# Casts of integer weights in 24 transfers, one per token tile, and squares, norm products and normalising of the middle stage placed later in the program order

## The chip, the cores and the metric

The kernel runs on all eight cores of one Trainium2 chip. Each core works on two of the sixteen sequences and shares nothing with the others, so every core executes the same program on other data. A core has the matrix engine (PE in the profile, with its weight loads as PEld), VectorE (DVE), ScalarE (ACT), GpSimd (POOL) and SyncE (SP), and 16 DMA engines that all transfers share. The time is the device time of the slowest core in microseconds (us).

## The reference

Two layers, each of an attention and a feed-forward part, with a layer norm before and after each part and a residual. Shapes: 16 sequences of 2048 tokens, width 1024.

```python
x = x + ln(attn0(ln(x)))     # Q, K, V = x@W + b; S = tril(Q K^T)/32; softmax(S) V   (one head of 1024)
x = x + ln(ffn0(ln(x)))      # xr, xk = mixes of x with the token before; sigmoid(xr Wr^T) * (relu(xk Wk^T)^2 Wv^T)
x = x + ln(attn1(ln(x)))     # h + gelu(softmax(Q K^T / 8) V) Wpost   (16 heads of 64)
x = x + ln(ffn1(ln(x)))      # (silu(x Wg^T) * (x Wu^T)) Wd^T, Wg, Wu, Wd int32 * 1/127, hidden 3072
```

## The kernel before

The program has three stages, written one after the other; each engine executes its own instructions strictly in the order in which Python wrote them.

The **first stage** (`phase_a1`) does the first attention. It runs over 32 token tiles of 128 tokens (`tile_step(T)`, 16 per sequence). A tile step prepares the tile eight ahead (`prep(T + 8)`: normalise and transpose it into `a_h0a` or `a_h0b`), multiplies scores (L473), takes the softmax, multiplies values (L517), chunks of the next group's queries (L417), and normalises and adds the result to x, stored as `s_x`. SP issues the loads `r_xa` (the tile to be normalised, a ring of three buffers) and `r_xt` (the same tile again for the residual, a ring of four) and the store, in program order, so that a wait of one holds the next. After tile 1 the program calls `weight_casts()`: twelve transfers on POOL's queue, each 4 chunks of an int32 weight matrix, 2 MB in and 1 MB of bfloat16 out, from HBM to HBM. Their result (`s_wg`, `s_wu`) is read only in the third stage, from 1474 us on.

The **middle stage** (`PhaseA2`) does the first feed-forward part and the projections of the second attention over 8 groups of 512 tokens. For group G it runs four `f_tile` (products with `b_fr`, then with `b_fv`, 16 matmuls each, 128x512), then for the next group four `keys` (16 matmuls with `b_fk`, ACT takes relu into a buffer `b_t`, DVE squares it into `b_ka`, L764), four `v_tile` (`b_wv`), four `qk` for the queries (`b_wq`) and four for the keys (`b_wk`). A `qk` call evicts its two banks into a buffer `b_t` (ACT for queries; DVE, L863, for keys), squares it into a second `b_t` (DVE, L859, for queries; ACT for keys), and later multiplies the squares with ones on PE (`norms`, L879, into the one bank `p_n`), from which DVE takes a maximum every second pair (L886). There are four `b_t` buffers. DVE also mixes each group's tokens with their predecessors (`mix`, L689 and L691, into `b_xk` and `b_xr`, eight pieces each).

Both stages normalise through `Rings.turn`: statistics on DVE (L141 to L144), a root on POOL (L151 to L160), a scaled copy on ACT into one of two buffers `r_h`, a transpose of eight 128x128 matmuls on PE (L209) into the one bank `p_t`, and a copy out of it on DVE (L213).

The **third stage** (`PhaseB`) interleaves the second attention with the second feed-forward part.

What sets the order around the change is a queue of postponed work in `Build`. `B.after(us, fn)` enters a function with a due time, the program's own clock `B.now` plus `us`; `B.tick(us)` advances that clock by the matmul time just written (8 matmuls count `8 * U` = 1.76) and writes whatever has come due, earliest first. So these numbers are no delays on the chip: they decide behind which matmuls, and ahead of which other instructions of its engine, a step is written. `B.until(table, key)` writes postponed work until an entry exists.

Of the kernel before, what the change touches and what calls it, by code (L numbers as in the profile page):

```python
# [10 lines left out]
ALU = mybir.AluOpType  # L11
# [206 lines left out]
class Rings:  # L218
# [43 lines left out]
    def turn(self, norm, src, ready, dst, dst_free, lag, then, used):  # L262

        B = self.B
        j, sc, bi, t = norm.run(src, ready)

        def apply():
            n = self.h_n
            self.h_n += 1
            h = self.h[n % 2]  # L270
            B.ACT.wait(t, B.until(self.h_done, n - 2) if n >= 2 else None)
            B.ACT.wait(*ready)
            ta = norm.done[j] = B.act(h[:], src[:], AF.Identity, scale=sc, bias=bi)
            used(ta, sc, bi, j, t)

            def flip():
                self.h_done[n], td = transpose_tile(B, h, B.p_t[:], dst, [ta], self.pt_free, dst_free())
                self.pt_free = td
                then(td)

            B.after(1.6, flip)

        B.after(lag, apply)


def phase_a1(B, W, SCR, R, A2):
# [276 lines left out]
    for T in range(32):  # L563
        tile_step(T)
        if T == 15:
            A2.load("f0_wkT", [t_sc[15]])
            A2.load("f0_wvT", [t_sc[15]])
        if T == 1:
            B.weight_casts()
        if T == 27:  # L570
            A2.load("f0_wrT", [B.g_done])
            A2.mix(0, "k", 0.0)
        if T == 28:
            A2.xr_free = t_sc[27]
            A2.mix(0, "r", 0.0)
# [6 lines left out]
class PhaseA2:  # L582
# [66 lines left out]
    def prep1(self, G, ti):  # L649
        B, R = self.B, self.R  # L650
        v = B.nc.vector
        T = 4 * G + ti
        n = 32 + T
        R.load_xa(n)
        dst = self.hx3[:, :, 8 + ti * 128: 8 + (ti + 1) * 128]

        def carry():
            if ti == 0:
                if G:
                    B.DVE.wait(B.until(self.mixr, G - 1), self.mixk[G - 1])  # L660
                if G % 4 == 0:
                    B.DVE.inc(v.memset(self.hx3[:, :, 7:8], 0.0))
                else:
                    B.DVE.inc(v.tensor_copy(self.hx3[:, :, 7:8], self.hx3[:, :, 519:520]))
                self.carry = B.DVE.tok()
            return [self.carry]

        def used(ta, sc, bi, j, t):
            R.xa_done[n] = ta
            R.load_xa(n + 3)  # L670

        R.turn(self.pre, R.xa[n % 3], [R.xa_tok[n]], dst, carry, 3.6, lambda t: self.tr1.__setitem__(T, t), used)

    def mix(self, G, which, gap):

# [79 lines left out]
    def keys(self, G, p):  # L755
        B = self.B
        i, bank, t = self.two("f0_wkT", self.xk, [B.until(self.mixk, G)], True, p)
        self.k_pe[(G, 2 * p + 1)] = t
        k = self.t2_take()
        B.ACT.wait(t, *self.t2_free[k])  # L760
        ta = B.act(self.t2[k][:], bank, AF.Relu)
        self.pair_free[i] = [ta]
        B.DVE.wait(ta, self.kv_pe[4 * G - 1])
        t = B.DVE.inc(B.nc.vector.tensor_tensor(self.ka[:, 2 * p * TG:(2 * p + 2) * TG], self.t2[k][:],  # L764
                                                self.t2[k][:], op=ALU.mult))
        self.t2_free[k] = [t]
        self.ka_tok[(G, 2 * p)] = self.ka_tok[(G, 2 * p + 1)] = t
        B.tick(8 * U)

    def f_tile(self, G, ti):  # L770
# [9 lines left out]
        t_th = B.act(self.th[:], bank, AF.Tanh, scale=0.5)  # L780
        self.pair_free[i] = [t_th]
        B.tick(8 * U)
        i, bank, t = self.two("f0_wvT", self.ka, [self.ka_tok[(G, oc)] for oc in range(8)], False, ti)
        self.kv_pe[T] = t
        ko, o, t_of = R.take_o()
        B.DVE.wait(t, t_th, t_of)
# [20 lines left out]
    def prep2(self, T, n, tp):  # L807
# [7 lines left out]
        def used(ta, sc, bi, j, t):  # L815
# [6 lines left out]
                B.nc.sync.dma_start(out=self.SCR["x2"][s, i * 128:(i + 1) * 128, :], in_=x[:]))  # L822
            R.load_xt(n + 4)

        R.turn(self.pre2, x, [tp], dst, lambda: [self.qk_pe] if G else [], 3.6,
               lambda t: self.tr2.__setitem__(T, t), used)

    def v_tile(self, G, ti):
# [15 lines left out]
    def qk(self, G, is_q, p):  # L844
# [10 lines left out]
        if is_q:  # L855
            B.ACT.wait(t, *self.t2_free[k1])
            te = B.act(q[:], bank, AF.Identity)
            B.DVE.wait(te, *self.t2_free[k2])
            ts = B.DVE.inc(v.tensor_tensor(sq[:], q[:], q[:], op=ALU.mult))  # L859
            out = self.SCR["q"][s, g, 2 * p: 2 * p + 2].rearrange("c p t -> p c t")  # L860
        else:
            B.DVE.wait(t, *self.t2_free[k1])
            te = B.DVE.inc(v.tensor_scalar(q[:], bank, 0.125, None, op0=ALU.mult))  # L863
            B.ACT.wait(te, *self.t2_free[k2])
            ts = B.act(sq[:], q[:], AF.Square)
            out = self.SCR["k"][s, 2 * p: 2 * p + 2].rearrange("c p t -> p c t")[:, :, g * TG:(g + 1) * TG]
        self.pair_free[i] = [te]
        B.SP.wait(te)
        td = B.slot(f"dQs{k1}").dma(nc.sync.dma_start(out=out, in_=q[:].rearrange("p (c t) -> p c t", t=TG)))
        self.t2_free[k1] = [td, ts]  # L870
        B.kvq_tok[(s, is_q, g, p)] = td

        def norms():
            B.PE.wait(ts)
            if p % 2 == 0:
                B.PE.wait(self.pn_free)
            for h in range(2):
# [8 lines left out]
                self.pn_free = self.qk_red[(G, is_q, p)] = B.DVE.inc(v.tensor_reduce(  # L886
                    self.nq[:, col: col + 1], B.p_n[:], axis=AX.X, op=ALU.max))

        B.after(3.0, norms)
        B.tick(8 * U)  # L890

    def bound(self, s):
# [504 lines left out]
def build_program():  # L1397
# [21 lines left out]
    B.negm_tok = {}  # L1419
    B.x1_tok = {}  # L1420

    def weight_casts():
        sl = B.slot("dCast")
        for hc in range(0, HC, 4):
            for nm in ("wg", "wu"):
                B.cast_tok = sl.dma(nc.gpsimd.dma_start(out=SCR[nm][hc:hc + 4], in_=W["f1_" + nm][hc:hc + 4]))

    B.weight_casts = weight_casts
    consts(B)
# [46 lines left out]
```

How the kernel before makes its waits and increments, by code:

```python
    def wait(self, *toks):  # L38
        for t in toks:
            if t is None:
                continue
            src, val = t
            if val > self.seen.get(src.name, 0):
                self.e.wait_ge(src.sem, val)
                self.seen[src.name] = val
# [1 line left out]
    def inc(self, ins):  # L47
        ins.then_inc(self.sem, 1)
        self.n += 1
        return (self, self.n)
# [1 line left out]
    def dma(self, ins):  # L52
        ins.then_inc(self.sem, 16)
        self.n += 16
        return (self, self.n)
```

## Time and profile before

| | us |
|---|---|
| median of three runs | 3606.54 |
| lowest of the three | 3601.89 |
| the profiled execution | 3593.33 |
| its span on the slowest core (core 6) | 3592.2 |
| its fastest core | 3572.2 |
| PE busy in it | 3137.9 (87%) |
| DVE, ACT, POOL busy | 1515.1, 1854.1, 637.1 |

Busy is the time in which an engine executed something. PE is busy for most of the span, so the question in each stretch is what fills the rest: each idle stretch of PE in the timeline is followed by the name of the engine and tile that ended it, in brackets. The stages take about 0 to 510 us, 510 to 1430 us and 1430 us to the end.

### The profile page before, as it was taken

How to read it: one execution, taken by the hardware profiler on the slowest of the kernel's cores; microseconds unless marked ns; L12 is line 12 of the kernel's file. 1: busy time of each engine (PE TensorE's matmuls, PEld its weight loads, DVE VectorE, ACT ScalarE, POOL GpSimd, SP SyncE). 2: the span in 40 equal slices, each digit the busy share in tenths (PEclk: the TensorE clock that was granted, in tenths of full speed). 3: DMA queues.
4: the chain of work that ended last, by engine and by line, in shares of the span. 5: the costliest groups of instructions: out<-in, count | busy, mean ns of one | idle time of the engine just before them, and what ended most of it. 6: DMA issues, size and time to landing. Idle time of an engine off the chain costs nothing.

```text
span 3592.2 us, 50262 instructions; the slowest of 8 cores (3572.2 to 3592.2 us)
## 1 busy us (share of the span) xinstructions
PE 3137.9 (87%) x17362; PEld 1286.3 (36%) x17670; DVE 1515.1 (42%) x2452; ACT 1854.1 (52%) x1948; POOL 637.1 (18%) x1103
## 2 busy tenths in 40 slices
PE   4829987788888887778989989999999989989888
PEld 2414443344333433223333333333333333333333
DVE  2415666565565533224433433334334343343332
ACT  1314433233333323886666676676676676776521
POOL 1313434022222112001021020030030030020111
PEclk9969999999999999999999999999999999999999
DMA  7784755433222223643423433433324334343132
GB/s 159 108 141 138 180 143 126 120 100 95 80 86 89 70 77 99 143 105 116 130 98 135 127 102 125 125 120 122 117 103 134 105 116 127 104 134 115 65 123 95
DMA packets 192232, 412.79 MB, mean 115 GB/s; under 512 B 49392, under 2 KB 73968, under 8 KB 190832
## 3 DMA queue, kind: packets, MB, share of 16 engines
q1 hardware_dynamic: 180144, 369.70, 31.9%
q0 software_dynamic: 11840, 39.85, 8.0%
q8 instruction: 147, 2.41, 0.3%
q14 instruction: 101, 0.83, 0.1%
HBM read 357.06 MB, written 104.86 MB: 129 GB/s over the span
## 4 chain that ended last, share of the span: by engine, by line
PE 67%; DVE 9%; ACT 8%; issue 5%; DMA 5%; POOL 2%; another core or an unknown queue 2%; DVEq 0%; SPq 0%; ACTq 0%; POOLq 0%
PE ps L1257 10%; PE ps L1305 10%; PE ps L1269 9%; PE ps L713 8%; PE p_t L1089 6%; PE ps L1070 5%; ACT c_pt L95 4%; PE p_n L1092 4%; PE ps L706 4%; PE ps L473 3%; PE ps L517 2%; PE p_n L417 2%; ACT b_t L95 1%; DMA r_xa<-x 1%
## 5 line engine op out<-in xcount | busy, mean ns | idle before, releaser
L95 ACT ACTIVATE c_pt<-ps,negm 128x1024 bf16<-128x1024 f32 x1024 | 1075.6, 1111 | 232.5 <-PE ps L1072 231.1
L1089 PE MATMUL p_t<-c_pt,c_v 128*64 128x512 bf16 x2048 | 409.2, 396 | 5.4 <-DVE c_pvs L1103 5.0
L1070 PE MATMUL ps<-c_q,c_k 64*128 64x512 bf16 x1024 | 330.8, 385 | 87.2 <-ACT c_pt L95 73.9
L1092 PE MATMUL p_n<-c_pt,ones 128*64 128x512 bf16 x2048 | 397.2, 384 | 0.0
L1305 PE MATMUL ps<-c_wd,c_hh 128*128 128x512 bf16 x1485 | 348.0, 383 | 27.7 <-DVE c_o L1195 20.9
L1257 PE MATMUL ps<-c_h,c_wg 128*128 128x512 bf16 x1476 | 358.1, 381 | 7.3 <-ACT c_pt L95 2.9
L1269 PE MATMUL ps<-c_h,c_wu 128*128 128x512 bf16 x1476 | 356.5, 380 | 5.8 <-DVE c_th L1263 3.0
L1072 PE MATMUL ps<-c_q,c_k 64*128 64x512 bf16 x1024 | 333.0, 387 | 0.0
L1263 DVE SCALAR_TENSOR_TENSOR c_th<-c_th,ps 128x512 f32<-128x512 f32 x192 | 132.1, 688 | 458.9 <-ACT c_th L95 458.9
L151 POOL TENSOR_SCALAR c_pof<-c_pof 128x1 f32<-128x1 f32 x32 | 6.6, 207 | 1440.2 <-DVE c_pof L144 1440.2
L95 ACT ACTIVATE c_th<-ps 128x512 f32<-128x512 f32 x192 | 114.6, 597 | 278.9 <-PE ps L1257 274.9
L1108 DVE RECIPROCAL c_sums<-c_sums 128x128 f32<-128x128 f32 x256 | 227.7, 922 | 0.7 <-DVE c_pvs L1103 0.7
L1305 PEld LDWEIGHTS ps<-c_wd,c_hh 128*128 128x128 bf16 x1536 | 143.3, 98 | 225.7 <-issue 70.7
L209 PE MATMUL p_t<-ident,r_h 128*128 128x128 bf16 x768 | 64.3, 232 | 180.5 <-ACT r_h L95 78.7
L1257 PEld LDWEIGHTS ps<-c_h,c_wg 128*128 128x128 bf16 x1536 | 137.6, 98 | 212.3 <-issue 69.7
L1269 PEld LDWEIGHTS ps<-c_h,c_wu 128*128 128x128 bf16 x1536 | 139.6, 98 | 204.4 <-issue 54.0
L1089 PEld LDWEIGHTS p_t<-c_pt,c_v 128*64 128x64 bf16 x2048 | 115.5, 109 | 255.5 <-issue 204.2
L1275 DVE TENSOR_TENSOR c_hh<-c_th,ps 128x512 bf16<-128x512 f32 x192 | 131.4, 684 | 178.4 <-PE ps L1269 178.3
L1070 PEld LDWEIGHTS ps<-c_q,c_k 64*128 64x128 bf16 x1024 | 66.2, 94 | 334.2 <-issue 332.8
L95 ACT ACTIVATE b_t<-ps 128x1024 bf16<-128x1024 f32 x60 | 61.3, 1022 | 167.7 <-PE ps L706 140.9
L1102 DVE COPY c_sums<-p_n 128x512 f32<-128x512 f32 x64 | 44.1, 689 | 235.6 <-PE p_n L1092 234.2
L1189 PE MATMUL ps<-c_wp,c_a 128*128 128x512 bf16 x490 | 125.0, 399 | 20.2 <-DVE c_o L1195 17.0
(191 smaller groups left out, 4289.8 us busy)
## 6 DMA issues: line engine op xcount, KB each, us to landing
c_wg<-s_wg SPq DMA_DIRECT2D x192, 256.0 KB, 2.7
c_wu<-s_wu SPq DMA_DIRECT2D x192, 256.0 KB, 3.0
s_x<-r_xt SPq DMA_DIRECT2D x64, 512.0 KB, 3.2
c_k<-s_k SPq DMA_DIRECT2D x64, 512.0 KB, 4.8
c_v<-s_v SPq DMA_DIRECT2D x64, 512.0 KB, 6.0
r_xa<-x SPq DMA_DIRECT2D x32, 512.0 KB, 5.8
r_xt<-x SPq DMA_DIRECT2D x32, 512.0 KB, 4.0
r_xa<-s_x SPq DMA_DIRECT2D x32, 512.0 KB, 5.5
```

Source lines behind the costliest of these rows:

```text
L95: return self.ACT.inc(self.nc.scalar.activation(*a, **k))
L706: ins = nc.tensor.matmul(out, w[:, dc * D + oc * 128: dc * D + (oc + 1) * 128], act[:, dc * TG:(dc + 1) * TG], start=(dc == 0), stop=(dc = ...
L713: ins = nc.tensor.matmul(out, act[:, dc * TG + ti * 128: dc * TG + (ti + 1) * 128], w[:, dc * D + half * 512: dc * D + (half + 1) * 512], ...
L1070: nc.tensor.matmul(bank[:, 0:512], k_[0:64, tc * 128:(tc + 1) * 128], q_[0:64, :], start=True, stop=True, tile_position=(0, 0))
L1072: t = PE.inc(nc.tensor.matmul(bank[:, 512:1024], k_[64:128, tc * 128:(tc + 1) * 128], q_[64:128, :], start=True, stop=True, tile_position= ...
L1089: nc.tensor.matmul(p_o[hd * 64:(hd + 1) * 64, :], v_[:, tc * 128 + hd * 64: tc * 128 + (hd + 1) * 64], p[:, hd * 512:(hd + 1) * 512], tile ...
L1092: ins = nc.tensor.matmul(p_l[hd * 64:(hd + 1) * 64, :], B.ones[:, 0:64], p[:, hd * 512:(hd + 1) * 512], tile_position=(0, hd * 64), **fl)
L1108: DVE.inc(v.reciprocal(self.sums[:, q4 * 128:(q4 + 1) * 128], self.sums[:, q4 * 128:(q4 + 1) * 128]))
L1257: ins = nc.tensor.matmul(pA, self.wg[j][:, dc * 128:(dc + 1) * 128], self.h3[:, dc * TG:(dc + 1) * TG], start=(dc == 0), stop=(dc == DC - 1))
L1263: t1 = B.DVE.inc(nc.vector.scalar_tensor_tensor(th[:], th[:], 1.0, pA, op0=ALU.add, op1=ALU.mult))
L1269: ins = nc.tensor.matmul(pB, self.wu[j][:, dc * 128:(dc + 1) * 128], self.h3[:, dc * TG:(dc + 1) * TG], start=(dc == 0), stop=(dc == DC - 1))
L1305: ins = nc.tensor.matmul(bank, self.hh[:, hc * TG + ti * 128: hc * TG + (ti + 1) * 128], wd[:, k * D + half * 512: k * D + (half + 1) * 51 ...
```

## The change

`weight_casts` becomes `weight_casts(k)`, one transfer of 2 chunks (1 MB in, 0.5 MB out), called after each of the tiles 2 to 25. In `Rings.turn` the transpose is postponed by 2.2 instead of 1.6, and in the middle stage the scaled copy by 4.2 instead of 3.6. The square of `keys` is postponed by 1.3, the square of `qk` by 1.4 (both were written at once), and `norms` by 5.0 instead of 3.0.

```diff
@@ Rings.turn
-            B.after(1.6, flip)
+            B.after(2.2, flip)
@@ phase_a1
-        if T == 1:
-            B.weight_casts()
+        if 2 <= T < 2 + HC:
+            B.weight_casts(T - 2)
@@ PhaseA2.prep1 (and the same number in prep2)
-        R.turn(self.pre, R.xa[n % 3], [R.xa_tok[n]], dst, carry, 3.6, lambda t: self.tr1.__setitem__(T, t), used)
+        R.turn(self.pre, R.xa[n % 3], [R.xa_tok[n]], dst, carry, 4.2, lambda t: self.tr1.__setitem__(T, t), used)
@@ PhaseA2.keys
-        B.DVE.wait(ta, self.kv_pe[4 * G - 1])
-        t = B.DVE.inc(B.nc.vector.tensor_tensor(self.ka[:, 2 * p * TG:(2 * p + 2) * TG], self.t2[k][:],
-                                                self.t2[k][:], op=ALU.mult))
-        self.t2_free[k] = [t]
-        self.ka_tok[(G, 2 * p)] = self.ka_tok[(G, 2 * p + 1)] = t
+
+        def square():
+            B.DVE.wait(ta, self.kv_pe[4 * G - 1])
+            t = B.DVE.inc(B.nc.vector.tensor_tensor(self.ka[:, 2 * p * TG:(2 * p + 2) * TG], self.t2[k][:],
+                                                    self.t2[k][:], op=ALU.mult))
+            self.t2_free[k] = [t]
+            self.ka_tok[(G, 2 * p)] = self.ka_tok[(G, 2 * p + 1)] = t
+
+        B.after(1.3, square)
@@ PhaseA2.f_tile
-        i, bank, t = self.two("f0_wvT", self.ka, [self.ka_tok[(G, oc)] for oc in range(8)], False, ti)
+        i, bank, t = self.two("f0_wvT", self.ka, [B.until(self.ka_tok, (G, oc)) for oc in range(8)], False, ti)
@@ PhaseA2.qk
-            B.DVE.wait(te, *self.t2_free[k2])
-            ts = B.DVE.inc(v.tensor_tensor(sq[:], q[:], q[:], op=ALU.mult))
...
-            B.ACT.wait(te, *self.t2_free[k2])
-            ts = B.act(sq[:], q[:], AF.Square)
...
+        def square():
+            if is_q:
+                B.DVE.wait(te, *sq_free)
+                res["t"] = B.DVE.inc(v.tensor_tensor(sq[:], q[:], q[:], op=ALU.mult))
+            else:
+                B.ACT.wait(te, *sq_free)
+                res["t"] = B.act(sq[:], q[:], AF.Square)
+            self.t2_free[k1] = [td, res["t"]]
 
         def norms():
-            B.PE.wait(ts)
+            B.PE.wait(res["t"])
...
-        B.after(3.0, norms)
+        B.after(1.4, square)
+        B.after(5.0, norms)
@@ build_program
-    def weight_casts():
-        sl = B.slot("dCast")
-        for hc in range(0, HC, 4):
-            for nm in ("wg", "wu"):
-                B.cast_tok = sl.dma(nc.gpsimd.dma_start(out=SCR[nm][hc:hc + 4], in_=W["f1_" + nm][hc:hc + 4]))
+    def weight_casts(k):
+        nm, hc = ("wg", "wu")[k % 2], k // 2 * 2
+        B.cast_tok = B.slot("dCast").dma(nc.gpsimd.dma_start(out=SCR[nm][hc:hc + 2], in_=W["f1_" + nm][hc:hc + 2]))
```

POOL's program early in the first stage, before: the last two of the twelve casts, which all stand in one row, and what follows them (`a_pre` is the root of a tile to be prepared, `a_post` that of a result, L546 the residual add).

```order
L1426 DMA s_wg<-f_wg 32x16384
L1426 DMA s_wu<-f_wu 32x16384
L151 TENSOR_SCALAR a_pre<-a_pre 128x1
L153 TENSOR_TENSOR a_pre<-a_pre,mhalf 128x1
L160 TENSOR_SCALAR a_pre<-a_pre 128x1
L546 TENSOR_TENSOR r_xt_76<-r_xt_76,r_o_80 128x1024
```

POOL's program in the same place, after:

```order
L546 TENSOR_TENSOR r_xt_76<-r_xt_76,r_o_80 128x1024
L1435 DMA s_wg<-f_wg 16x16384
L151 TENSOR_SCALAR a_pre<-a_pre 128x1
L153 TENSOR_TENSOR a_pre<-a_pre,mhalf 128x1
L160 TENSOR_SCALAR a_pre<-a_pre 128x1
L533 TENSOR_TENSOR a_post<-a_sm 128x1
L535 TENSOR_SCALAR a_post<-a_post 128x1
L151 TENSOR_SCALAR a_post<-a_post 128x1
L153 TENSOR_TENSOR a_post<-a_post,mhalf 128x1
L157 TENSOR_TENSOR a_post<-a_post 128x1
L160 TENSOR_SCALAR a_post<-a_post 128x1
L546 TENSOR_TENSOR r_xt_77<-r_xt_77,r_o_81 128x1024
```

One cast, of half the rows, now stands between the adds of two tiles.

PE's program in a group of the middle stage, from its value tiles (`b_wv`) to its second query pair (`b_wq`), before; L209 are transposes, L879 the norm products:

```order
L713 MATMUL ps<-b_wv,b_h_91 128x512 x56
L209 MATMUL p_t<-ident,r_h_82 128x128 x8
L713 MATMUL ps<-b_wv,b_h_91 128x512 x8
L209 MATMUL p_t<-ident,r_h_83 128x128 x8
L706 MATMUL ps<-b_h_91,b_wq 128x512 x8
L209 MATMUL p_t<-ident,r_h_82 128x128 x8
L706 MATMUL ps<-b_h_91,b_wq 128x512 x16
L879 MATMUL p_n<-b_t_103,ones 32x512 x2
L706 MATMUL ps<-b_h_91,b_wq 128x512 x8
L209 MATMUL p_t<-ident,r_h_83 128x128 x8
L706 MATMUL ps<-b_h_91,b_wq 128x512 x8
L879 MATMUL p_n<-b_t_105,ones 32x512 x2
```

The same place of PE's program, after (L889 are the norm products):

```order
L713 MATMUL ps<-b_wv,b_h_91 128x512 x64
L209 MATMUL p_t<-ident,r_h_82 128x128 x8
L706 MATMUL ps<-b_h_91,b_wq 128x512 x16
L209 MATMUL p_t<-ident,r_h_83 128x128 x8
L209 MATMUL p_t<-ident,r_h_82 128x128 x8
L706 MATMUL ps<-b_h_91,b_wq 128x512 x8
L889 MATMUL p_n<-b_t_103,ones 32x512 x2
L706 MATMUL ps<-b_h_91,b_wq 128x512 x8
L209 MATMUL p_t<-ident,r_h_83 128x128 x8
L706 MATMUL ps<-b_h_91,b_wq 128x512 x16
L889 MATMUL p_n<-b_t_105,ones 32x512 x2
L706 MATMUL ps<-b_h_91,b_wq 128x512 x16
```

The first two transposes stand 8 matmuls later, the second and third now stand next to each other, and a pair's norm product stands behind the whole next pair instead of behind its first half (behind the first pair two transposes count for part of it); all pairs that follow keep this.

DVE's program at the end of the `keys` of a group, before (L764 is the square, L689 and L691 a piece of `mix`, L213 the copy after a transpose):

```order
L764 TENSOR_TENSOR b_ka<-b_t_104 128x1024
L689 TENSOR_TENSOR b_d_100<-b_hx 128x512
L691 SCALAR_TENSOR_TENSOR b_xr<-b_d_100,b_mu,b_hx 128x512
L689 TENSOR_TENSOR b_d_101<-b_hx 128x512
L691 SCALAR_TENSOR_TENSOR b_xr<-b_d_101,b_mu,b_hx 128x512
L213 COPY b_h_91<-p_t 128x8x128
L764 TENSOR_TENSOR b_ka<-b_t_105 128x1024
```

The same place of DVE's program, after (L766 is the square):

```order
L689 TENSOR_TENSOR b_d_100<-b_hx 128x512
L691 SCALAR_TENSOR_TENSOR b_xr<-b_d_100,b_mu,b_hx 128x512
L213 COPY b_h_91<-p_t 128x8x128
L766 TENSOR_TENSOR b_ka<-b_t_104 128x1024
L689 TENSOR_TENSOR b_d_101<-b_hx 128x512
L691 SCALAR_TENSOR_TENSOR b_xr<-b_d_101,b_mu,b_hx 128x512
L213 COPY b_h_91<-p_t 128x8x128
L766 TENSOR_TENSOR b_ka<-b_t_105 128x1024
```

A copy now stands ahead of the third square, and both of the last two copies stand close to the end. From the first score products of the third stage on, PE's order is the same but for one norm product that stands two score pairs later.

## Rows read from the trace of the kernel before

**Rows 1.** The page: busy time of each engine, share of the span, instructions.

```profile
PE 3137.9 (87%) x17362; PEld 1286.3 (36%) x17670; DVE 1515.1 (42%) x2452; ACT 1854.1 (52%) x1948; POOL 637.1 (18%) x1103
```

**Rows 2.** Busy time by stretch, core 6; last three: granted PE clock, DMA share, GB/s.

```profile
122.00:251.00 129.00, 47.44 (x260) 22.97 (x261) 28.03 (x57) 20.27 (x31) 26.55 (x54) 0.70 0.97 126
300.00:380.00 80.00, 77.29 (x460) 38.07 (x467) 46.14 (x82) 34.43 (x42) 30.26 (x61) 0.99 0.33 112
...
660.00:1400.00 740.00, 643.61 (x3175) 289.58 (x3237) 385.56 (x632) 239.53 (x221) 177.60 (x326) 0.99 0.29 89
1700.00:3592.00 1892.00, 1778.56 (x10001) 675.03 (x10184) 719.58 (x1091) 1186.21 (x1241) 230.18 (x324) 0.98 0.35 115
```

**Rows 3.** PE's timeline around the casts: start, length, work, idle before and releaser.

```profile
121.66 3.62 PE L517 MATMUL ps<-a_wv,a_h0a 128*128 128x512 bf16 x16
125.11 1.89 PE L417 MATMUL p_n<-a_h0a,a_m 128*128 128x512 bf16 x8
131.53 1.01 PE L209 MATMUL p_t<-ident,r_h 128*128 128x128 bf16 x8 [4.53 <-ACT r_h L95]
132.33 3.62 PE L473 MATMUL ps<-a_h0a,a_g 128*128 128x512 bf16 x8
...
174.19 1.01 PE L209 MATMUL p_t<-ident,r_h 128*128 128x128 bf16 x8 [11.63 <-ACT r_h L95]
...
251.32 1.01 PE L209 MATMUL p_t<-ident,r_h 128*128 128x128 bf16 x8 [64.84 <-DVE r_o L525]
```

**Rows 4.** The chain of work that ended last, its two longest pieces there.

```profile
132.59 66.36 another core or an unknown queue
...
199.43 47.06 DMA r_xa<-x
```

**Rows 5.** DMA queues and issues from 122 to 251 us, core 6.

```profile
q0 software_dynamic: 576, 12.58, 86.3%
q1 hardware_dynamic: 989, 3.62, 10.2%
...
r_xa<-x SPq DMA_DIRECT2D x3, 512.0 KB, 38.0
```

**Rows 6.** The casts' line: issue time on POOL, minimum, median, maximum in ns.

```profile
L1426 POOL DMA_DIRECT2D s_wg<-f_wg x6: 501/501/620, 122.5 to 127.5; - x6
```

**Rows 7.** DMA issues from 300 to 380 us, core 6.

```profile
r_xa<-x SPq DMA_DIRECT2D x6, 512.0 KB, 4.1
```

**Rows 8.** Busy time by stretch, on core 0 (first), core 4 and core 6 (last).

```profile
380.00:420.00 40.00, 39.05 (x248) 20.12 (x251) 25.00 (x55) 20.67 (x31) 24.93 (x46) 1.00 1.03 205
...
380.00:420.00 40.00, 39.59 (x225) 19.29 (x226) 24.75 (x56) 17.61 (x28) 23.06 (x45) 0.88 0.98 196
...
396.00:400.00 4.00, 3.91 (x24) 2.19 (x24) 3.69 (x9) 0.69 (x1) 2.29 (x8) 0.81 1.12 185
```

**Rows 9.** Groups by line: the norm products; busy, mean ns, idle before by releaser.

```profile
L879 PE MATMUL p_n<-b_t,ones 128*32 128x512 bf16 x128 | 25.1, 383 | 49.9 <-ACT b_t L95 29.1 <-DVE b_t L859 12.3 <-DVE b_xk L691 8.6
```

**Rows 10.** Waits of PE from 660 to 1365 us: total, times, longest.

```profile
PE p_t L209 <- DVE b_ka L764: 24.3, 12, 2.5
PE p_t L209 <- ACT r_h L95: 13.7, 20, 1.2
```

**Rows 11.** PE's timeline in one group of the middle stage.

```profile
774.78 0.61 PE L209 MATMUL p_t<-ident,r_h 128*128 128x128 bf16 x8 [0.72 <-ACT r_h L95]
...
802.98 3.63 PE L706 MATMUL ps<-b_h,b_wk 128*128 128x512 bf16 x15
807.64 0.39 PE L879 MATMUL p_n<-b_t,ones 128*32 128x512 bf16 x2 [1.03 <-ACT b_t L95]
```

**Rows 12.** DVE's timeline in the same group.

```profile
780.38 0.69 DVE L141 BATCH_NORM_STATS2 b_pre<-r_xa 128x6 f32<-128x512 f32 x1 [2.02 <-DMA r_xa<-s_x]
...
805.06 1.23 DVE L863 TENSOR_SCALAR b_t<-ps 128x1024 bf16<-128x1024 f32 x1 [2.62 <-PE ps L706]
```

**Rows 13.** ACT's timeline in the same group.

```profile
806.44 1.06 ACT L95 ACTIVATE b_t<-b_t 128x1024 bf16<-128x1024 bf16 x1 [4.03 <-DVE b_t L863]
```

More of the change, by code:

```diff
@@ L823, in used @@
             R.load_xt(n + 4)
-        R.turn(self.pre2, x, [tp], dst, lambda: [self.qk_pe] if G else [], 3.6,
+        R.turn(self.pre2, x, [tp], dst, lambda: [self.qk_pe] if G else [], 4.2,
                lambda t: self.tr2.__setitem__(T, t), used)
@@ L869, in qk @@
         td = B.slot(f"dQs{k1}").dma(nc.sync.dma_start(out=out, in_=q[:].rearrange("p (c t) -> p c t", t=TG)))
-        self.t2_free[k1] = [td, ts]
         B.kvq_tok[(s, is_q, g, p)] = td
+        sq_free = self.t2_free[k2]
+        res = {}
+        def square():
[6 more added lines that the diff above has]
+            self.t2_free[k1] = [td, res["t"]]
         def norms():
-            B.PE.wait(ts)
+            B.PE.wait(res["t"])
             if p % 2 == 0:
```

## Prediction

> **What bounds the kernel now.** I read the page first: PE is busy for 87% of the span, the next engine, ACT, for 52% [rows 1]. The windows by stretch then say where the other 13% lie: in the third stage PE is busy for 1778.56 of 1892 us, in the middle stage for 643.61 of 740, and from 122 to 251 us for 47.44 of 129 [rows 2]. So PE sets the pace, and a change pays where it fills PE's idle time.
>
> The early hole is three waits in PE's timeline, 4.53, 11.63 and 64.84 us, each before a transpose [rows 3]; they are 81.0 of the 81.56 us that PE is idle there. A transpose waits for a normalised tile, that for its load, and the chain of waits names the cause: 66.36 us that end SP's wait for a landing (no engine's name, because a queue released it), then 47.06 us of the load of `r_xa` itself [rows 4]. In the same stretch POOL's queue, q0, takes 86.3% of the DMA engines' time and SP's, q1, 10.2%, and a load of 512 KB lands after 38 us [rows 5] where it otherwise needs 4.1 [rows 7]. The twelve casts, issued in one row, do that. The first wait also holds POOL's own time: the roots stand behind twelve issues of 0.5 us [rows 6].
>
> In the middle stage the waits are of two sorts. Norm products wait 49.9 us in all, 64 times, for the square before them [rows 9]. Transposes wait 24.3 us, 12 times, for the bank `p_t`, whose copy stands on DVE behind a square (`b_ka`) that ACT has not fed yet, and 13.7 us, 20 times, for ACT's scaled copy [rows 10]; one of each of the two sorts is in [rows 11].
>
> **The casts.** Removed: the three waits, 81.0 us, and what the clock loses behind them. Behind the first, 8 matmuls of 512 columns take 3.62 us where 8 take 1.89 before it [rows 3], which is the lower of the clock's two levels, 1.2 instead of 2.4 GHz, 1.7 us lost; two longer waits follow, so I estimate 2 us for each of the three, 6 in all. Together 87 us, on the path.
>
> Added: the same bytes, 86.3% of 129 us = 111 us of all engines [rows 5], now in 24 pieces of 111 / 24 = 4.6 us. How often do they come? From 300 to 380 us six tiles are loaded [rows 7], so a tile there takes 13.3 us, and by that 24 tiles 320. A piece is thus drained before the next is issued; the DMA share of 0.33 there [rows 2] becomes about 0.33 + 4.6 / 13.3 = 0.68. A load that meets a cast lands at most 4.6 us later. That is hidden by the ring: a tile's load is issued about three tiles before its statistics need it, 40 us against 4.1 + 4.6. Without that cover it would cost 24 x 4.6 = 110 us. The 24 issues on POOL cost 24 x 0.5 = 12 us [rows 6], beside PE: each stands alone behind a tile's add, and POOL is busy 30.26 of 80 us [rows 2]. What may not be hidden is the clock. At a DMA share near 1 core 4 was granted 0.88 of its clock, core 0 1.00, over 40 us [rows 8]; at a share of 0.33 core 6 had 0.99 [rows 2]. Ends of this cost: 0, and 0.12 x 320 = 38 us; I take 7, near the row at 0.33, because the share stays well under 1 except around tile 15, where two weight loads also run. First stage: 87 - 7 = 80 us gained, between 49 and 87.
>
> **The norm products.** A pair is 16 matmuls, 3.45 us (125.11 - 121.66 [rows 3]). Before, the product stands behind half a pair, 1.73 us; a keys pair's eviction (1.23 us on DVE [rows 12]) and square (1.06 on ACT [rows 13]) with their handovers take that and the wait of 1.03 [rows 11], 2.8 us. After, it stands behind a whole pair, 3.45 us: enough by 0.7 us, and for query pairs, whose waits are shorter, by more. The square itself moves behind whatever came due earlier on its engine. For queries that is at most two `mix` pieces on DVE, about 2.3 us, which the slack of 1.3 does not always cover, though the pieces run while the eviction is still going. So I count 45 of the 49.9 us [rows 9]; bounds 25 and 49.9. The reduction on DVE and the next user of the four `b_t` buffers come one pair later and find them free, since the products now end before the second pair after.
>
> **The transposes.** Two effects against each other. In `keys`, the transposes stand further back and one copy now comes ahead of the third square. DVE's work there is the same (eight `b_xr` pieces, four squares, statistics), so it still ends late: I take that of the two waits per group one goes, that is half of 24.3 [rows 10], 12 us. Behind the value tiles, the second and third transpose now stand together, with one bank. In DVE's order the statistics of the group's fourth tile stand ahead of the second copy, and these wait for a load that is issued only when the first tile is done: in the group shown they started at 780.38, after 2.02 us of waiting [rows 12]. PE reached its first transpose there at 774.06 (774.78 less 0.72 [rows 11]); after the change 8 matmuls, a transpose (about 0.5), 16 matmuls and another come first, 1.73 + 0.5 + 3.45 + 0.5, so it is at the third at 780.2. The bank is free only behind the statistics (about 1.6, two halves of 0.69 and their sum) and the copy (0.7), near 782.7: a wait of about 2.5 us, in the six groups that prepare another, 15 us lost. Against it the 13.7 us of [rows 10] mostly go, because every transpose comes at least 8 matmuls later. Net 12 + 13 - 15 = 10 us; ends -15 (only the new wait) and 38 (both waits of [rows 10], no new one).
>
> In the first group, where everything hangs on one chain (normalise, transpose, mix, keys), statistics of the last residual tile now stand ahead of the last copy: I take 3 us lost. The last group is a chain as well and stays. The third stage keeps its order.
>
> Sum for the middle stage: 45 + 10 - 3 = 52 us, between 7 (25 - 15 - 3) and 88 (49.9 + 38).
>
> **Sum.** 3593.33 - 80 - 52 = 3461 for an execution like the profiled one. The median of the runs stands 13.2 us above the profiled execution, so I forecast 3474 us, a ratio of 0.963.
>
> **Rivals.**
> First, the casts may still hold the loads. For: the engines gave SP's queue only a tenth beside them [rows 5]. If every tile's load took the 47.06 us of [rows 4], three buffers would allow a tile each 15.7 us instead of 13.3, 24 x 2.4 = 58 us: 3474 + 58 = 3532. Against: that was a queue of twelve; one piece drains in a third of a tile. The Trainium skill (DMA: Bandwidth & Descriptors, section Queues, rings and completion order) says that an engine takes turns between its queues packet by packet, a packet being some 9 to 17 descriptors. By that a load's eight rows per engine would pass behind one cast packet, an estimated 9.3 us (111 / 12), and this rival would cost nothing. The trace disagrees, with 38 us [rows 5], so its price stays.
>
> Second, the clock dips through all of tiles 2 to 25 as on core 4 [rows 8]: 38 us instead of 7, 3505.
>
> Third, the middle stage gives back what it wins: DVE's in-order squares, pieces and copies become the bound, and the later squares make copies late. For: DVE is busy 385.56 of 740 us [rows 2] and its work comes in bursts. Then 7 us are left of 52: 3519. The change would then do only half of what it says.
>
> Fourth, on the other side, the clock falls with denser work. For 4 us core 6 was granted 0.81 [rows 8]. Held over 320 us of the first stage and PE's 644 us of the middle stage [rows 2], that costs 964 x 0.19 / 0.81 = 226 us instead of 7: 3474 + 219 = 3693, slower than now by 2.4%; it turns the sign from a mean clock of 0.87 downward (964 x 0.13 / 0.87 = 144). Against: with PE busy 77.29 of 80 us the clock was 0.99, and over 1892 us at 94% it was 0.98 [rows 2]. The Trainium skill (TensorE: Matmul & The Clock Gate, section Part 1) names a limit on peak current that holds cores at 13/16 of the clock when several cores of a die run dense matmuls. By that rule this rival would be the likeliest case. The trace shows no such stretch at full PE load [rows 2], only moments like that of [rows 8].
>
> **How the numbers follow.** Forecast 0.76; casts hold loads 0.06; clock in the casts' tiles 0.06; middle stage gives back 0.10; clock everywhere 0.02. The range reaches from both parts at their better ends (87 + 88, 3432), rounded to 3430, to a little above the second and third rival, 3523. A measurement of this kernel tells about 2% from no change, that is 3534: the forecast and the first three rivals lie below, the first barely. Faster 0.92, same 0.06, slower 0.02.
>
> **What would show it.** Right: no idle stretch of PE over 10 us between 120 and 250 us; loads of `r_xa` landing within 10 us in the first stage; the first stage ending some 80 us earlier; idle time before norm products under 10 us in all; a wait of some 2.5 us at the third transpose of a group, ended by the copy out of `p_t` or by what stands ahead of it; the stretch that now runs from 660 to 1400 us shorter by about 45 us. The forecast fails if that stretch shrinks by less than 15, or if q0 is never empty between tiles 2 and 25.

## The result and the profile after

The changed kernel takes 0.9675 of the time of the kernel before (95% interval 0.9642 to 0.9709): faster. Its profiled execution took 3484.66 us against 3593.33 us, 108.7 us less; the forecast was a ratio of 0.963, and 132 us less for such an execution. The median of all its runs, 3524.36 us, lies higher because in three of the six one half of the cores was granted a lower clock, and such runs are left out of every ratio here, as are cores 0 to 3 of e3 and cores 4 to 7 of e9 from the table below; the other three took 3483.51, 3484.66 and 3489.62 us.

Busy time of each engine, from the page [rows 1]:

```profile
PE 3162.8 (91%) x17670; PEld 1287.4 (37%) x17670; DVE 1514.3 (43%) x2452; ACT 1854.3 (53%) x1948; POOL 648.2 (19%) x1115
```

The groups by line up to 1330 us: the norm products [rows 9] and the transposes.

```profile
L889 PE MATMUL p_n<-b_t,ones 128*32 128x512 bf16 x128 | 25.6, 396 | 0.0
L209 PE MATMUL p_t<-ident,r_h 128*128 128x128 bf16 x768 | 66.0, 236 | 130.4 <-ACT r_h L95 67.8 <-DVE b_h L213 38.6 <-DVE b_hx L213 13.7
```

The norm products wait no more. The transposes do, 130.4 us, and in the middle stage the view now names the copies out of `p_t`, into `b_h` and `b_hx`.

The stretches of [rows 2] that hold the casts, with granted clock, DMA share and GB/s last:

```profile
122.00:251.00 129.00, 125.52 (x764) 62.50 (x763) 79.00 (x149) 55.02 (x76) 62.40 (x124) 1.00 0.81 171
300.00:380.00 80.00, 53.73 (x310) 26.27 (x308) 35.87 (x67) 24.76 (x36) 29.18 (x56) 0.83 0.95 180
```

The hole of [rows 3] is gone, 125.52 us of 129 at full clock. A new one has come later. PE's and DVE's timelines show it, and the chain of waits says what it is made of:

```profile
364.58 1.01 PE L209 MATMUL p_t<-ident,r_h 128*128 128x128 bf16 x8 [24.55 <-ACT r_h L95]
```

```profile
359.83 0.69 DVE L141 BATCH_NORM_STATS2 a_pre<-r_xa 128x6 f32<-128x512 f32 x1 [26.42 <-DMA r_xa<-x]
```

```profile
294.56 12.28 DMA s_x<-r_xt
307.83 14.54 DMA s_x<-r_xt
...
322.85 36.89 DMA r_xa<-x
```

These are two stores and a load that were late in SP's queue. The DMA view says what was in their way. From 122 to 251 us:

```profile
q0 software_dynamic: 352, 5.77, 38.5%
...
r_xa<-x SPq DMA_DIRECT2D x11, 512.0 KB, 8.1
```

The same view from 320 to 340 us:

```profile
q0 software_dynamic: 560, 2.55, 98.8%
q1 hardware_dynamic: 170, 0.63, 10.7%
...
r_xa<-x SPq DMA_DIRECT2D x1, 512.0 KB, 36.9
```

Alone, a cast takes 38.5% x 129 / 11 = 4.5 us of all engines, and a load beside it lands after 8.1 us. From 320 to 340 us q1 is down to a tenth again, as in [rows 5]. POOL's timeline shows why: after tile 15 it issues two weight loads and then goes on with a cast per tile.

```profile
288.34 1.00 POOL L639 DMA_DIRECT2D b_fk<-f_wkT  x1 [0.23 <-issue]
289.34 0.89 POOL L639 DMA_DIRECT2D b_fv<-f_wvT  x1
290.22 0.53 POOL L1435 DMA_DIRECT2D s_wu<-f_wu  x1
...
330.20 0.60 POOL L1435 DMA_DIRECT2D s_wg<-f_wg  x1
```

The weight loads take 22.5 and 40.4 us to land, the second thus until 329.7; the DMA view has it so:

```profile
b_fv<-f_wvT POOLq DMA_DIRECT2D x1, 2048.0 KB, 40.4
```

By 330.20 six casts have been issued behind them in q0. They land one after the other, some 5 us apart, between 334.6 and 359.5 us, and the load of `r_xa` above at 359.7.

To split the time, take from PE's timeline on each core the start of the first product with `b_fr` in groups 1, 2 and 8. This gives the first stage, the first group, six groups, and the rest (last group and third stage). Medians over the cores, us, of every kernel in this study but e11 (by this division the first stage of the kernel before ends at 576 us, where the section on its time and profile said about 510):

| kernel | first stage | group 1 | groups 2 to 7 | rest |
|---|---|---|---|---|
| before | 576.4 | 132.5 | 623.2 | 2255.2 |
| changed | 512.6 | 130.0 | 585.5 | 2244.5 |
| casts alone (e1) | 513.9 | 132.4 | 623.2 | 2251.3 |
| middle stage alone (e2) | 574.8 | 131.0 | 585.8 | 2246.9 |
| norm products alone (e3) | 572.1 | 126.5 | 584.8 | 2251.8 |
| transposes alone (e6) | 575.2 | 138.0 | 631.2 | 2251.0 |
| small casts in a row (e7) | 575.7 | 131.3 | 582.6 | 2245.7 |
| casts, gap 15 to 17 (e4) | 497.5 | 131.0 | 585.5 | 2247.3 |
| casts, gap 15 to 19 (e8) | 485.3 | 130.2 | 584.8 | 2244.7 |
| mix spread (e5) | 513.5 | 130.6 | 559.0 | 2246.5 |
| gap and spread (e9) | 485.4 | 129.8 | 558.1 | 2247.6 |
| the same, transposes back (e10) | 489.0 | 126.8 | 584.8 | 2251.1 |
| row of short pieces (e12) | 546.4 | 129.6 | 583.4 | 2244.4 |

The change gave 64 us in the first stage, 2 in the first group, 38 in the six and 11 in the rest. The forecast was 80 and 52. So the middle stage as a whole came out (51), and the first stage fell short by 16.

PE's waits in the six groups on the slowest core (total, times, longest); before they were those of [rows 10] and the 49.9 us of [rows 9]:

```profile
PE p_t L209 <- DVE b_h L213: 23.1, 6, 3.9
PE p_t L209 <- DVE b_hx L213: 12.5, 5, 4.3
```

On the other cores the first of these is the same and the second lies between 5.6 and 10.0 us.

### The profile page after: what moved, and what is told of

Its sections match the earlier page's. It is cut to its first block, busy times and chain, and to the rows that moved or that the text cites. A ratio compares the mean times of both kernels' runs of the same rounds, so it can differ in the third digit from the quotient of the medians.

```text
span 3483.5 us, 50592 instructions; the slowest of 8 cores (3457.6 to 3483.5 us)
## 1 busy us (share of the span) xinstructions
PE 3162.8 (91%) x17670; PEld 1287.4 (37%) x17670; DVE 1514.3 (43%) x2452; ACT 1854.3 (53%) x1948; POOL 648.2 (19%) x1115
## 4 chain that ended last, share of the span: by engine, by line
PE 75%; DMA 7%; DVE 6%; ACT 6%; issue 4%; POOL 2%; DVEq 0%; SPq 0%; ACTq 0%; POOLq 0%
PE ps L1268 10%; PE ps L1316 10%; PE ps L1280 10%; PE ps L713 9%; PE ps L706 7%; PE p_t L1100 6%; PE ps L1081 6%; PE p_n L1103 5%; ACT c_pt L95 4%; PE ps L473 3%; PE ps L517 2%; PE p_n L417 2%; DMA a_wkT<-l_wkT 1%; DMA s_x<-r_xt 1%; DMA r_xa<-x 1%
## 5 line engine op out<-in xcount | busy, mean ns | idle before, releaser
L1316 PE MATMUL ps<-c_wd,c_hh 128*128 128x512 bf16 x1536 | 351.4, 382 | 23.1 <-DVE c_o L1206 21.0
L1268 PE MATMUL ps<-c_h,c_wg 128*128 128x512 bf16 x1536 | 366.2, 381 | 1.2 <-DVE c_h L213 0.9
L1280 PE MATMUL ps<-c_h,c_wu 128*128 128x512 bf16 x1536 | 364.7, 380 | 0.0
L1083 PE MATMUL ps<-c_q,c_k 64*128 64x512 bf16 x1024 | 334.6, 389 | 0.0
L1286 DVE TENSOR_TENSOR c_hh<-c_th,ps 128x512 bf16<-128x512 f32 x192 | 131.3, 684 | 180.3 <-PE ps L1280 174.9
L209 PE MATMUL p_t<-ident,r_h 128*128 128x128 bf16 x768 | 66.0, 236 | 130.4 <-ACT r_h L95 67.8
L141 DVE BATCH_NORM_STATS2 c_pof<-c_o 128x6 f32<-128x512 f32 x32 | 22.2, 694 | 272.7 <-ACT c_o L95 272.7
```

The lines of the kernel that those rows point to most:

```text
L1083: t = PE.inc(nc.tensor.matmul(bank[:, 512:1024], k_[64:128, tc * 128:(tc + 1) * 128], q_[64:128, :], start=True, stop=True, tile_position= ...
L1268: ins = nc.tensor.matmul(pA, self.wg[j][:, dc * 128:(dc + 1) * 128], self.h3[:, dc * TG:(dc + 1) * TG], start=(dc == 0), stop=(dc == DC - 1))
L1280: ins = nc.tensor.matmul(pB, self.wu[j][:, dc * 128:(dc + 1) * 128], self.h3[:, dc * TG:(dc + 1) * TG], start=(dc == 0), stop=(dc == DC - 1))
L1316: ins = nc.tensor.matmul(bank, self.hh[:, hc * TG + ti * 128: hc * TG + (ti + 1) * 128], wd[:, k * D + half * 512: k * D + (half + 1) * 51 ...
```

## Experiments

**The parts apart.** Three kernels. e1 is the kernel before with the new casts alone (`weight_casts(k)` as in the change):

```diff
-        if T == 1:
-            B.weight_casts()
+        if 2 <= T < 2 + HC:
+            B.weight_casts(T - 2)
```

e2 is the changed kernel with these two places as before. e3 is the kernel before with the new `qk` alone:

```diff
-        B.after(3.0, norms)
+        B.after(1.4, square)
+        B.after(5.0, norms)
```

> The kernel before with the 24 small casts, and nothing else of the change. Theory A (the parts add up; the casts' gain is what the first stage shows, 578.84 - 510.52 = 68 us, with one stall of about 25 us left near tile 18 because weight loads of tile 15 hold the casts back): 68 us less than before, ratio 0.981; the middle stage as before, 104 us a group. Theory B (the first stage is shorter only because the transposes stand further back too): under 50 us, ratio above 0.986. As the prediction had it: 80 us, ratio 0.978, no stall of PE over 10 us.

> The changed kernel with the twelve casts of before: squares, norm products and normalising written later, nothing else. Theory A (the parts add up): 108.7 - 68 = 40 us less than before, ratio 0.989; 99 us a group, first stage as long as before. Theory B (the middle stage gains only because it starts beside less traffic): under 20 us, ratio above 0.994. As the prediction had it: 52 us, ratio 0.9855.

> The kernel before with the later squares and norm products of the queries and keys (qk) alone; the transposes, the scaled copies and the square of the feed-forward keys stay where they were. Theory A (the norm products gain all of their 49.9 us, and the transposes give back some 10 us with the clock that their longer waits cost): 45 to 50 us less than before, so more than the middle part as a whole; ratio 0.987; waits of up to 2.5 us before transposes stay, none before norm products. Theory B (the middle part gains through both steps): 30 us or less, ratio 0.992, less than the middle part as a whole.

Ratios: casts alone 0.9825 (0.9809 to 0.9841), middle stage alone 0.9875 (0.9855 to 0.9895), norm products alone 0.9862 (0.9842 to 0.9881). Each first expectation held in the main: the parts add up (0.9825 x 0.9875 = 0.970), and the norm products alone do as much as the whole middle part, in the six groups 623.2 - 584.8 = 38 us against 37. So the later transposes gave nothing here.

**The transposes alone.** On the kernel before, with `prep2` as `prep1` and the square of `keys` in a function of its own:

```diff
-            B.after(1.6, flip)
+            B.after(2.2, flip)
-        R.turn(self.pre, R.xa[n % 3], [R.xa_tok[n]], dst, carry, 3.6, lambda t: self.tr1.__setitem__(T, t), used)
+        R.turn(self.pre, R.xa[n % 3], [R.xa_tok[n]], dst, carry, 4.2, lambda t: self.tr1.__setitem__(T, t), used)
...
+        B.after(1.3, square)
```

> The kernel before with the later transposes, scaled copies and square of the feed-forward keys alone; casts, squares and norm products of the queries and keys as before. Theory A (this part exchanges waits for others of the same size): within 8 us of the kernel before, ratio 0.998 to 1.002; about 104 us a group; waits of 3.9 us for the copy of b_h in place of those for b_ka. As the prediction had it (10 us gained): ratio 0.997, between 0.989 and 1.004. Theory B (the part helps only where the norm products have gone from the path): slower by 10 us or more, ratio above 1.003.

Ratio 1.005 (1.003 to 1.0071): slower by 11 to 26 us, in the profiled executions 8 in the six groups and 5.5 in the first, with 4 given back in the rest. By its numbers that is the last expectation; but beside the later norm products (e2 against e3) the step gave nothing either, so its condition must be another. In its six groups PE waited so:

```profile
PE p_t L209 <- DVE b_h L213: 23.2, 6, 3.9
PE p_n L883 <- ACT b_t L95: 21.5, 19, 1.4
PE p_t L209 <- DVE b_hx L213: 12.6, 5, 3.2
PE p_n L883 <- DVE b_xk L691: 7.2, 5, 1.5
PE p_n L883 <- DVE b_t L863: 6.2, 14, 0.5
```

The waits of [rows 10] were exchanged for others of the same total: 24.3 for `b_ka` in twelve pieces became 23.2 for `b_h` in six, and those for `r_h` became waits for `b_hx`.

**Why the copy is late.** DVE's timeline around the changed kernel's wait of 3.86 us before the fourth transpose of a group:

```profile
1087.52 0.67 DVE L766 TENSOR_TENSOR b_ka<-b_t 128x1024 bf16<-128x1024 bf16 x1
1088.11 0.42 DVE L689 TENSOR_TENSOR b_d<-b_hx 128x512 bf16<-128x512 bf16 x1
1088.63 0.75 DVE L691 SCALAR_TENSOR_TENSOR b_xr<-b_d,b_mu,b_hx 128x512 bf16<-128x512 bf16 x1
1089.30 0.42 DVE L689 TENSOR_TENSOR b_d<-b_hx 128x512 bf16<-128x512 bf16 x1
1089.82 0.75 DVE L691 SCALAR_TENSOR_TENSOR b_xr<-b_d,b_mu,b_hx 128x512 bf16<-128x512 bf16 x1
1090.49 0.68 DVE L213 COPY b_h<-p_t 128x1024 bf16<-128x1024 bf16 x1
```

No row has idle time: the copy, fed by a transpose at 1083.44, stands behind a square and pieces of `mix`. The fourth transpose has a second condition, ACT's scaled copy:

```profile
1089.86 1.24 ACT L95 ACTIVATE r_h<-r_xt,b_pre 128x1024 bf16<-128x1024 f32 x1 [5.34 <-POOL b_pre L160]
```

It ends at 1091.10, the copy out of `p_t` at 1091.17, and the transpose starts at 1091.36. In all six groups the two end within 0.1 us of each other. The scaled copy is late because its statistics on DVE, from 1086.01 on, stand behind pieces of `mix` too. These pieces are not urgent, since `b_xr` is read in the next group. So I wrote them further apart.

On the changed kernel:

```diff
-                self.mix(G + 1, "r", 1.7)
+                self.mix(G + 1, "r", 3.0)
```

> The changed kernel with one number altered: the eight pieces of mix into b_xr are written 3.0 apart instead of 1.7, so that some of them move from ahead of the third copy out of p_t in a group to behind it, into the value tiles, where DVE idles for 10 us. Theory A (the wait of 3.86 us before the fourth transpose of each group comes from DVE's queue of squares and pieces): 23.1 us of these waits fall under 6, the slow matmuls behind them (about 2.6 us each) go too; 20 to 33 us less than the changed kernel, ratio 0.958 to 0.962 to the kernel before. Theory B (the copy is late for another reason, ACT's scaled copy or the statistics): within 8 us of the changed kernel, ratio 0.966 to 0.970. Theory C (the later pieces hold the next group's copies into b_hx): waits before transposes move there, no gain or slower.

Ratio 0.9634 (0.9603 to 0.9665); 26.5 us less in the six groups, and nothing elsewhere: the first expectation in its gain, though the ratio was to be 0.962 or less, and the wait before the fourth transpose fell to 11.1 us, not under 6. The waits view now puts it down to a piece of `mix`:

```profile
PE p_t L209 <- DVE b_d L689: 11.1, 6, 2.0
PE p_t L209 <- DVE b_hx L213: 7.7, 5, 2.5
```

But PE doesn't need that piece. Before the transpose at 979.30 the two timelines have:

```profile
977.50 0.68 DVE L213 COPY b_h<-p_t 128x1024 bf16<-128x1024 bf16 x1
977.80 1.24 ACT L95 ACTIVATE r_h<-r_xt,b_pre 128x1024 bf16<-128x1024 f32 x1 [2.94 <-POOL b_pre L160]
```

The copy out of `p_t` was done 1.12 us before the transpose, the scaled copy 0.26, and so it is in all six groups. What is left is thus a wait for the scaled copy, which the second expectation had named as the cause of the whole.

**Spacing or size of the casts.** On the changed kernel:

```diff
-        if 2 <= T < 2 + HC:
-            B.weight_casts(T - 2)
+        if T == 1:
+            for k in range(HC):
+                B.weight_casts(k)
```

> The changed kernel with its 24 small casts all issued in one row after tile 1. Theory A (what helps is that a cast is drained before the next is issued; the size does not matter): the stall of some 65 us is back, the first stage as long as before; ratio 0.987 as with the twelve large casts and the changed middle stage. Theory B (smaller transfers let the loads in): stalls together under 40 us, ratio under 0.980.

Ratio 0.9879 (0.9852 to 0.9906), first stage as long as before: with packets of this length, spacing is what helps. The last of its three stalls in PE's timeline:

```profile
253.92 1.01 PE L209 MATMUL p_t<-ident,r_h 128*128 128x128 bf16 x8 [57.81 <-DVE r_o L525]
```

**The weight loads of tile 15.** e4, on the changed kernel:

```diff
-        if 2 <= T < 2 + HC:
-            B.weight_casts(T - 2)
+        if 2 <= T < 15:
+            B.weight_casts(T - 2)
+        if 18 <= T < 29:
+            B.weight_casts(T - 5)
```

> The changed kernel with the casts after tiles 2 to 14 and 18 to 28, so that none is issued behind the two weight loads of tile 15. Theory A (the stall of 24.6 us near 365 us comes from casts that pile up behind these loads in one queue): the stall goes, with 2 to 8 us of clock behind it; 25 to 32 us less than the changed kernel, ratio 0.961 to the kernel before. Theory B (24 casts are more than the loads bear, and the stall comes at another tile): within 8 us of the changed kernel, ratio 0.9675 to 0.970, a stall over 10 us elsewhere. Theory C (the clock falls where the casts now run): the stall goes, under 15 us gained, granted clock under 0.95 between 250 and 500 us.

Ratio 0.9668 (0.9652 to 0.9685), hardly below the changed kernel's; 15 us less in the first stage. No expectation was met: a stall stayed, at the same place.

```profile
356.42 1.01 PE L209 MATMUL p_t<-ident,r_h 128*128 128x128 bf16 x8 [10.81 <-ACT r_h L95]
```

Here the second weight load took 44.7 us, and three casts were issued before 340 us, when it landed. Hence e8, with two tiles more of a gap (`if 20 <= T < 31` and `T - 7` in the second pair):

> The changed kernel with the casts after tiles 2 to 14 and 20 to 30, two tiles later than in the run before with a gap at 15 to 17, where three casts still queued behind the weight loads, which took 45 us to land, and a stall of 10.8 us was left. Theory A (any cast behind these loads piles up; with none there is no stall): no stall over 4 us before transposes between 120 and 480 us, first stage ending 8 to 12 us earlier than with the gap at 15 to 17 and some 24 us earlier than in the changed kernel; ratio 0.961 to 0.965 to the kernel before. Theory B (the two weight loads alone, beside the tile loads, cause the 10.8 us): the stall stays between 8 and 12 us, ratio 0.967.

Two runs give its ratio, 3459.91 and 3463.96 us beside 3593.7 on average for the kernel before, which is 0.963 (no interval). First stage 485.3 us, 27 less than changed; PE's waits for transposes from 122 to 420 us fell from 26.1 to 5.0:

```profile
L209 PE MATMUL p_t<-ident,r_h 128*128 128x128 bf16 x208 | 15.8, 219 | 5.0 <-ACT r_h L95 5.0
```

The first expectation held: the loads themselves do not stall PE, casts behind them do.

**Both, and what the transposes are worth then.** e9 is e5 with e8's gap; e10 is e9 with the edit of e6 undone; e11 is e9 with 3.4 for 3.0.

> The changed kernel with both improvements: casts after tiles 2 to 14 and 20 to 30, pieces of mix into b_xr 3.0 apart. Theory A (the parts add up: 25 us in the first stage, 27 in six groups of the middle stage): 52 us less than the changed kernel, about 3433 us, ratio 0.955 to the kernel before. Theory B (denser work costs clock in the later stages): under 40 us, ratio 0.959 or more.

> As the run with both improvements, but transposes, scaled copies and the square of the feed-forward keys where the kernel before had them. Theory A (the later transposes are worth their forecast 10 us once DVE's queue is not bunched): 8 to 15 us slower than the run with both, ratio 0.958. Theory B (they are worth nothing in any order, or less): within 5 us of it, or faster, ratio 0.954 to 0.956.

> As the run with both improvements, with the pieces of mix 3.4 apart instead of 3.0. Theory A (the 2 us per group that the fourth transpose still waits stand behind one piece of mix): some 8 to 12 us less, ratio 0.952. Theory C (the last pieces now stand ahead of the next group's first copy into b_hx, which must wait for them): the same or slower by up to 10 us.

Ratios 0.9566 (0.9539 to 0.9593), 0.9633 (0.9619 to 0.9648) and 0.955 (0.9531 to 0.9569). By the table e9 is 52 us below the changed kernel, about what the parts gave apart (27 each); by the ratios it is 0.0109 x 3594 = 39, with some 16 either way. e11 can't be told from e9, so the last piece was not what held its 2 us; in e9 too the scaled copy ends last, 0.26 us before the fourth transpose. The surprise is e10: 26.7 us slower in the six groups, more than any expectation, and there no faster than e3, which has the old gap of 1.7. The waits in the six groups, of e9 and then of e10:

```profile
PE p_t L209 <- DVE b_d L691: 11.1, 6, 2.0
PE p_t L209 <- DVE b_hx L213: 5.7, 5, 1.9
```

```profile
PE p_t L209 <- ACT r_h L95: 35.7, 28, 2.6
```

With the transposes early, PE reaches them before ACT's scaled copy is there; with the pieces bunched, before the bank is free and the scaled copy ready. Neither edit (e3, 24.6 + 11.0), the pieces alone (e10, 35.7) and the transposes alone (changed, 23.1 + 12.5; 29 to 33 on its other cores) all leave some 30 to 36 us of waits; both together leave 17.

**Long packets.** Last, the row of e7 in short pieces: the same bytes, moved by partition and chunk, 1024 elements at a time in place of 16384.

```diff
@@ weight_casts(k), the inner call alone
-dma_start(out=SCR[nm][hc:hc + 2], in_=W["f1_" + nm][hc:hc + 2])
+dma_start(out=SCR[nm][hc:hc + 2].rearrange("c p d -> p c d"),
+          in_=W["f1_" + nm][hc:hc + 2].rearrange("c p d -> p c d"))
```

> The changed kernel with its 24 small casts in one row after tile 1, as in the run with the row, but each cast written with the token of the partition ahead of the chunk, so that it moves pieces of 1024 elements (4 KB in, 2 KB out) instead of runs of 16384. The same bytes in the same queue at the same moment. Theory A (the engines take turns between queues by the packet, and a packet of a cast, 2.3 to 3.1 us long, keeps a load's rows waiting eight times; the weight loads of tile 15, with packets of 0.2 us, let loads pass in 8.5 us): loads land within 15 us although the row is queued, the stalls of 16 and 58 us fall under 10 in all; ratio near the changed kernel's or better, 0.962 to 0.972, unless the short pieces make the casts much slower. Theory B (a load waits for the backlog in the queue, whatever its packets): stalls of 60 us or more as with the row, ratio 0.986 to 0.990.

Ratio 0.9812 (0.9783 to 0.984), between the two expectations: neither held. The first stage took 546 us, 29 less than e7's. The DMA view from 126 to 253 us, of e7 and then of this kernel:

```profile
q0 software_dynamic: 752, 12.06, 84.8%
q1 hardware_dynamic: 926, 3.40, 10.3%
...
r_xa<-x SPq DMA_DIRECT2D x3, 512.0 KB, 42.6
```

```profile
q0 software_dynamic: 5640, 10.88, 79.0%
q1 hardware_dynamic: 2160, 7.87, 21.8%
...
r_xa<-x SPq DMA_DIRECT2D x6, 512.0 KB, 19.3
```

A packet of a cast falls from 84.8% x 127 x 16 / 752 = 2.29 us to 0.28, q1's share doubles, and a load lands in less than half the time, with the same row queued. So the length of a cast's packets makes a good half of the delay. What makes the rest is open.

## Why the prediction was right or wrong

The time lies in the range, 0.9675 where 0.963 was forecast, and the first rival took place only for the length of one queue. Two of the signs of being right did not come: a load landed after 36.9 us, not within 10, and the first stage ended 64 us earlier, not 80.

**The casts: right in mechanism, one step false.** The gross gain, 87 us, is what e8 shows where nothing piles up (576.4 - 485.3 = 91), and a piece costs 4.5 us against 4.6. The step that failed is "A piece is thus drained before the next is issued". It holds except behind the two weight loads of tile 15, which occupy the same queue for 40 us, three tiles. The prediction knew of them but charged them to the clock alone; the trace of before had their landing, 37.2 us for the second:

```profile
b_fv<-f_wvT POOLq DMA_DIRECT2D x1, 2048.0 KB, 37.2
```

Their price was the stall of 24.55 us. In the sum 87 - 24.55 = 62 should have stood in place of 80; 64 were measured.

**The clock beside casts: no cost.** At a DMA share of 0.81 the clock was 1.00 over 129 us, so the 7 us set aside were not spent; the second rival is out. So is the fourth: the stretch 1600 to 3482 us kept 0.98.

**First rival: its mechanism is real, its reach was mis-sized.** It set the loads' delay over all tiles; it came at one place, at 24.55 instead of 58 us, and e4 and e8 show it to be this. I had weighed a rule of the Trainium skill (DMA: Bandwidth & Descriptors, section Queues, rings and completion order), turns packet by packet, against a load of 38 us and dismissed it. e12 bears out that packets matter (a load lands after 42.6 us beside long ones, 19.3 beside short), but not the 9.3 us that I had estimated by the page's rule.

**The norm products: right.** 45 of 49.9 us forecast; no wait is left, 38 us came in the six groups, 6.0 in the first, and e3's ratio means 0.0138 x 3594 = 50 us.

**The transposes: the term that was off.** 10 us forecast, none measured beside the norm products, 8 lost in six groups without them. The `r_h` waits of [rows 10] went, and the new wait at the third transpose came (12.5 us on the slowest core, 5.6 to 10.0 on the others, forecast 15). What failed is "I take that of the two waits per group one goes": one did go, and the other grew from 2.5 to 3.9 us, because the copy out of `p_t` that must come first, and the statistics that the scaled copy needs, kept their places behind pieces of `mix`. The prediction had named those pieces and not asked which of them stand ahead of either. By e9 and e10 the edit is worth 27 us once fewer do.

**First group and rest.** A loss of 3 us was forecast for the first group, 2.5 were gained: the norm products count there too (e3: 6.0), less what the transposes lose (e2 against e3: 4.5). The last group was to "stay". Its waits for the scaled copy fell from 9.4 to 4.9 us (the longest, 7.5 us before, is now two of 2.45), and 7.2 us of waits before its norm products went; against that some 3 us of waits came where the third stage begins. That makes some 8 of the 11 us of the rest; unchanged code differs by 4 there (e1).

That the middle stage came to 51 beside 52 is therefore in part luck: the transposes' 10 us did not come, and what made up for them was 5 us more from the norm products, a first group that gained instead of losing 3, and a last group that did not stay.

**Third rival.** It lost as a sum, but what it named, pieces and squares on DVE that make copies late, is what ate the transposes' gain.

## What to carry to other kernels

When transfers are spread so that each drains before the next, list everything else that is issued on the same queue: a few long loads at one moment rebuild the backlog. When a wait has two conditions that end at nearly the same time, an edit that moves one shows nothing; look for what stands ahead of the other in its engine's order, and change both before judging either. Work that is not due until the next round belongs behind what the bottleneck waits for.

## What the hardware showed that I had not expected

**A long wait costs more than itself.** In the changed kernel, PE's timeline after a wait of 3.86 us, and after one of 1.77 us at the same place in e5:

```profile
1091.36 1.01 PE L209 MATMUL p_t<-ident,r_h 128*128 128x128 bf16 x8 [3.86 <-DVE b_h L213]
1092.16 16.52 PE L713 MATMUL ps<-b_wv,b_h 128*128 128x512 bf16 x64
```

```profile
979.30 0.61 PE L209 MATMUL p_t<-ident,r_h 128*128 128x128 bf16 x8 [1.77 <-DVE b_d L689]
979.74 13.98 PE L713 MATMUL ps<-b_wv,b_h 128*128 128x512 bf16 x64
```

The same 64 matmuls take 2.5 us longer, and the windows give the granted clock as 0.50, the lower of its two levels, from 1091 to 1096 us. So a wait of 3.86 us cost about 6.8, counting the transpose (1.01 instead of 0.61):

```profile
1091.00:1096.00 5.00, 4.64 (x17) 2.16 (x18) 4.79 (x10) 1.01 (x2) 0.16 (x1) 0.50 0.47 151
```

Waits of 2.46 us in e3 are followed by a shorter dip, 0.57 from 1043 to 1047 us on core 5; after 1.77 us there is none, 1.00 from 979 to 984. This fits what e5 gained. On the two cores shown here its six groups took 560.2 us instead of 594.8, 34.6 less: 17 of shorter waits and 6 x 2.9 = 17.4 of what had followed them.

**A piece of mix beside POOL.** One of the eight pieces in each of the six groups takes 2.66 us instead of 0.75 while POOL's residual add runs:

```profile
1081.81 2.54 POOL L803 TENSOR_TENSOR r_xt<-r_xt,r_o 128x1024 f32<-128x1024 f32 x1
```

```profile
1082.24 2.66 DVE L691 SCALAR_TENSOR_TENSOR b_xr<-b_d,b_mu,b_hx 128x512 bf16<-128x512 bf16 x1
```

The Trainium skill (GPSIMD Engine Reference, section 1. Specifications) says that GpSimd's way to SBUF is shared with VectorE and contended by VectorE's instructions with two inputs there, as this piece has. The overlap agrees, 1.9 us lost; that the one slows the other was not tried apart. In the changed kernel this piece stands on DVE ahead of the statistics and the copy that the fourth transpose waits for; what that wait would be without it was not tried either.
